# A graph kernel that takes its edge weights from a second sort in place of counts and lookups

## The edit

A second word is packed for each edge, keyed by destination, relation and source, and sorted by the same network, which is now a class that runs twice. In the second order the edges of one destination and relation lie side by side. The first and the last position of each run are spread over the run by prefix maxima and suffix minima (11 doublings along the row, then 7 across the partitions), and the weight of an edge is the reciprocal of their difference plus one. The counting and the lookup are gone. The degrees come from a 65th column of ones in the first pass. The edges are loaded in rows of 1650 on 125 partitions, one transfer each, and the weights' load moves from SyncE's queue to ScalarE's. Of the first table, 8 pairs are made ahead of the first sort, 8 between the sorts and 9 behind the second one, in the program order of TensorE and ScalarE. The passes use the edges in the second order; the adjacency still uses the first. The sorter's own steps are those of the kernel before; the decoding of the first order is too, without the list of block owners.

```diff
+class Sorter:
+    def run(self, linker, words=None):
...
+    def load(self):
+        c, v = self.c, self.c.nc.vector
+        keyv, othv, relv = (t[:, 0:LW] for t in self.tmp[0:3])
+        with c.stage("loadedges") as (block,):
+            @block.vector
+            def _(dve):
+                v.memset(keyv, PADNODE).then_inc(self.filled, 1)
+                v.memset(othv, PADNODE - 2).then_inc(self.filled, 1)
+                v.memset(relv, R).then_inc(self.filled, 1)
             @block.sync
             def _(sp):
-                sp.wait_ge(filled, len(self.sources) + 1)
-                for dst_sb, src_dram in self.sources:
-                    sp.dma_start(dst_sb[0:P - 1, :],
-                                 src_dram[0:(P - 1) * EC].rearrange("(p c) -> p c", c=EC)).then_inc(loaded, 16)
-                    sp.dma_start(dst_sb[P - 1:P, 0:ETAIL],
-                                 src_dram[(P - 1) * EC:E].rearrange("(p c) -> p c", p=1)).then_inc(loaded, 16)
...
+                for n, (to, src) in enumerate(((keyv, self.key), (othv, self.other), (relv, self.relation))):
+                    sp.wait_ge(self.filled, n + 1)
+                    sp.dma_start(to[0:LP, :], src.rearrange("(p c) -> p c", c=LW)).then_inc(self.loaded, 16)
...
+    def pack(self, sb):
+                link(v.scalar_tensor_tensor(field, keyv, float(RB), relv, ALU.mult, ALU.add))
+                link(v.tensor_scalar(field, field, float(-QMID), None, ALU.add))
+                self.signed(link, words[:, 0:LW], field, flag, fieldi, othv)
...
+    def by_group(self, sb):
+        sorter.run(self.linker, words)
...
+                self.numbers(link, q, t, spare, i0, order)
+                link(v.tensor_tensor(a[:, 1:COLS], q[:, 1:COLS], q[:, 0:COLS - 1], ALU.not_equal))
+                link(v.tensor_tensor(a[:, 0:1], q[:, 0:1], carry[:, 0:1], ALU.not_equal))
+                link(v.tensor_copy(b[:, 0:COLS - 1], a[:, 1:COLS]))
+                link(v.tensor_tensor(b[:, COLS - 1:COLS], q[:, COLS - 1:COLS], carry[:, 1:2], ALU.not_equal))
+                dve.wait_ge(placed, 1)
+                link(v.tensor_tensor(a, a, at[:, :], ALU.mult))
+                link(v.tensor_scalar(b, b, -FAR, FAR, ALU.mult, ALU.add))
+                link(v.tensor_tensor(b, b, at[:, :], ALU.add))
+                starts, ends = (a, first), (b, last)
+                for n in range(FREE):
+                    w = 1 << n
+                    have, give = starts[n % 2], starts[1 - n % 2]
+                    link(v.tensor_tensor(give[:, w:COLS], have[:, w:COLS], have[:, 0:COLS - w], ALU.max))
+                    link(v.tensor_copy(give[:, 0:w], have[:, 0:w]))
+                    have, give = ends[n % 2], ends[1 - n % 2]
+                    link(v.tensor_tensor(give[:, 0:COLS - w], have[:, 0:COLS - w], have[:, w:COLS], ALU.min))
+                    link(v.tensor_copy(give[:, COLS - w:COLS], have[:, COLS - w:COLS]))
+                start, end = starts[FREE % 2], ends[FREE % 2]
+                link(v.tensor_copy(edge[:, 0:1], start[:, COLS - 1:COLS]))
+                v.tensor_copy(edge[:, 1:2], end[:, 0:1]).then_inc(edged, 1)
...
+                link(v.tensor_scalar(start, start, carry[:, 0:1], None, ALU.max))
+                link(v.tensor_scalar(end, end, carry[:, 1:2], 1.0, ALU.min, ALU.add))
+                v.tensor_tensor(end, end, start, ALU.subtract).then_inc(counted, 1)
+                dve.wait_ge(sorter.lifted, turn_of(TOP, 1, False))
...
+                link(v.reciprocal(out.weight[:, :], out.weight[:, :]))
+                dve.wait_ge(self.ownerin, 16)
...
+                pe.wait_ge(counted, 1)
+                end = (tmp[1][:, :].bitcast(fp32), ping[1][:, :])[FREE % 2]
+                for g in range(GROUPS):
+                    last = nc.tensor.transpose(quad[:, g * P:(g + 1) * P], end[:, g * P:(g + 1) * P], c.ident[:, :])
+                last.then_inc(flipped, 1)
...
-        rows = sb(f"{name}_rows", [P, 2, GRP, width], fp32)
+        rows = sb(f"{name}_rows", [P, 2, GRP, width + 1], fp32)
...
-                    o.link(nc.vector.tensor_tensor(at, at, c.bank[4 + h][:, u * width:(u + 1) * width].rearrange(
+                    o.link(nc.vector.tensor_tensor(at, at, c.bank[4 + h][:, u * (width + 1):(u + 1) * (width + 1)].rearrange(
...
+            nc.vector.memset(rows[:, :, :, width:width + 1], 1.0)
...
-                if lo == 0:
-                    for h in range(2):
-                        sp.dma_start(self.w[h * D:(h + 1) * D, :].rearrange("d (r k) -> d r k", k=D),
-                                     self.weight.rearrange("r d k -> d r k")).then_inc(weights, 16)
...
+                if lo == 0:
+                    for h in range(2):
+                        act.dma_start(self.w[h * D:(h + 1) * D, :].rearrange("d (r k) -> d r k", k=D),
+                                      self.weight.rearrange("r d k -> d r k")).then_inc(weights, 16)
...
-def relation_weights(c, edges, counts):
...
+                    if l == 0:
+                        link(v.tensor_scalar(invdeg[:, :], acc[:, 0:NB, D], 1.0, None, ALU.max))
+                        link(v.reciprocal(invdeg[:, :], invdeg[:, :]))
 
...
-                        table = RelationTable(c, "rtable0", xall, L0_W[0], ytab, sb)
-                        by_dst.load(ping, work)
-                        table.run(0, 8)
-                        by_dst.run(ping, words, work)
-                        table.run(8, PAIRED)
...
-                        relation_weights(c, to_dst, counts)
...
+                orders = Orders(c, sb, dst, src, relation, dst_owners, tile_rows, chunk_ends, to_dst)
+                table = RelationTable(c, "rtable0", xall, L0_W[0], ytab, sb)
+                orders.load()
+                table.run(0, 8)
+                orders.pack(sb)
+                orders.by_tile(sb)
+                table.run(8, 16)
+                orders.by_group(sb)
+                table.run(16, PAIRED)
             with ExitStack() as tmp:
```

More of the change, by code:

```diff
@@ L194, in turn_of @@
     return 2 + 4 * (k - FREE - 1) + (0 if back else 2) + h + 1
[L197 to L219, removed]
+LW = 1650
@@ new lines, with __init__ @@
+LP = E // LW
+assert LP * LW == E and LP <= P and LW >= EC
+QBASE = 1024
+QMID = PADNODE * RB // 2
+QLOW = 13
+FAR = float(1 << 20)
+class Sorter:
+    def __init__(self, c, name, ping):
+        self.c, self.name, self.ping = c, name, ping
+        with c.stage(name, "sorted", "turned", "lifted") as (block, *sems):
+            self.sort, self.turned, self.lifted = sems
+    def run(self, linker, words=None):
+        c, nc, v, ping = self.c, self.c.nc, self.c.nc.vector, self.ping
+        quad, sort, turned, lifted = c.quad, self.sort, self.turned, self.lifted
+        last_turn = TOP if words is not None else TOP - 1
+        with c.stage(f"{self.name}run") as (block,):
@@ L221, in _, with after @@
             @block.vector
             def _(dve):
[L223 to L226, removed]
+                n = 0
+                done, lift, cur = [0, 0], [0, 0], [0, 0]
+                def after(halves):
+                    if max(lift[h] for h in halves):
+                        dve.wait_ge(lifted, max(lift[h] for h in halves))
+                    if max(done[h] for h in halves):
+                        dve.wait_ge(sort, max(done[h] for h in halves))
@@ new lines, in stage @@
+                def stage(halves, bit):
+                    nonlocal n
+                    lo, hi = HALF * halves[0], HALF * (halves[-1] + 1)
+                    have, give = (ping[cur[halves[0]] ^ t][:, lo:hi].rearrange("p (n t w) -> p n t w", t=2, w=1 << bit)
+                                  for t in range(2))
+                    after(halves)
+                    v.tensor_tensor(give[:, :, 0, :], have[:, :, 0, :], have[:, :, 1, :], ALU.min).then_inc(sort, 1)
+                    v.tensor_tensor(give[:, :, 1, :], have[:, :, 0, :], have[:, :, 1, :], ALU.max).then_inc(sort, 1)
+                    n += 2
+                    for h in halves:
+                        done[h], lift[h], cur[h] = n, 0, cur[h] ^ 1
@@ new lines, in flip @@
+                def flip(k):
+                    nonlocal n
+                    tile = ping[cur[0]]
+                    after((0, 1))
+                    if k < FREE - 1:
+                        q = tile[:, :].rearrange("p (n q w) -> p n q w", q=4, w=1 << k)[:, :, 1:3, :]
+                        v.tensor_scalar(q, q, -1.0, None, ALU.mult).then_inc(sort, 1)
+                        n += 1
+                    else:
+                        for h, s in enumerate((1.0, -1.0)):
+                            q = tile[:, h * HALF:(h + 1) * HALF]
+                            v.tensor_scalar(q, q, c.oddrow[:, 0:1], s, ALU.mult, ALU.mult).then_inc(sort, 1)
+                        n += 2
+                    done[:] = n, n
@@ new lines, in turn @@
+                def turn(k, h, back):
+                    lift[h], cur[h] = turn_of(k, h, back), cur[h] ^ 1
```

(211 more changed lines are left out.)

510 lines of the change are left out of this document (161 added, 349 removed).

## The computation

```python
def _rgcn_conv(x, src, dst, edge_type, W_r, W_root, b):
    seg = dst * r + edge_type
    agg = segment_sum(x[src], seg, n * r).reshape(n, r, d)
    cnt = segment_sum(ones, seg, n * r).reshape(n, r, 1)
    mean = agg / maximum(cnt, 1.0)
    return einsum('nrd,rdk->nk', mean, W_r) + x @ W_root + b
```

## Where the time went without the edit

| what | before |
|---|---|
| time, median of 3 runs | 15240.79 us (15223.32 to 15278.52) |
| time of the profiled execution | 15313.56 us |
| span of the profiled execution | 15311.7 us |
| mean granted TensorE clock | 0.691 |
| VectorE busy | 10538.9 us (69%) |
| TensorE busy | 9848.7 us (64%) |
| ScalarE busy | 4226.7 us (28%) |
| GpSimd busy | 3770.8 us (25%) |
| DMA | 2007.87 MB, mean 131 GB/s |

### Its profile

The page is one execution under the profiler, slowest core; times in us unless marked ns, Lnnn a source line. Parts: engine busy times, 40 slices in busy tenths (PEclk is TensorE's granted clock), DMA queues, the critical chain, the costliest instruction groups (busy, mean ns, idle before and its releaser), DMA issues. The chain is left out here.

```text
span 15311.7 us, 191957 instructions
## 1 busy us (share of the span) xinstructions
PE 9848.7 (64%) x36395; PEld 5916.4 (39%) x36396; DVE 10538.9 (69%) x16294; ACT 4226.7 (28%) x5923; POOL 3770.8 (25%) x3692
## 2 busy tenths in 40 slices
PE   3271388566666668666666694666665666667988
PEld 1131288455555544555555233222222222222333
DVE  6927766677777731777777306999998999996021
ACT  2140022111111125111111001666655566665000
POOL 0000000077777721777777000000000000000000
PEclk8575555555555558555555795888888888889999
DMA  2030000055555555555555792444443544444856
GB/s 105 21 169 0 0 0 0 20 131 141 140 141 139 141 109 237 140 140 140 139 140 136 155 283 64 145 141 141 142 132 113 151 140 141 142 136 145 299 204 245
DMA packets 1927196, 2007.87 MB, mean 131 GB/s; under 512 B 248160, under 2 KB 1657184, under 8 KB 1889185
## 3 DMA queue, kind: packets, MB, share of 16 engines
q1 hardware_dynamic: 1199426, 1607.29, 34.2%
q10 hardware_dynamic: 616320, 280.77, 6.4%
q0 software_dynamic: 111200, 116.88, 5.6%
HBM read 1230.58 MB, written 773.47 MB: 131 GB/s over the span
## 5 line engine op out<-in xcount | busy, mean ns | idle before, releaser
L550 POOL DMA_INDIRECT rpass_G<-relation_products,rpass_ib x3424 | 3653.7, 1067 | 1104.8 <-issue 1000.1
L640 PE MATMUL bank<-rpass_rows,rpass_onehot 128*128 128x64 f32 x6848 | 1490.8, 408 | 1155.3 <-DVE rpass_rows L599 1150.6
L640 PEld LDWEIGHTS bank<-rpass_rows,rpass_onehot 128*128 128x128 f32 x6848 | 1417.7, 315 | 1255.1 <-issue 1255.1
L1856 PE MATMUL bank<-gatasums_L,gata_tab 128*65 128x448 f32 x2744 | 1345.4, 643 | 731.7 <-DVE gatasums_L L1695 729.4
L1856 PE MATMUL bank<-gatbsums_L,gatb_tab 128*65 128x448 f32 x2744 | 1355.3, 647 | 715.4 <-DVE gatbsums_L L1695 714.3
L900 ACT ACTIVATE adj_turned<-quad 128x512 f32<-128x512 f32 x856 | 464.5, 595 | 4333.1 <-PE bank L889 4279.0
L868 DVE SCALAR_TENSOR_TENSOR adj_tile<-adj_tile,adj_keep,quad 128x128 f32<-128x128 f32 x3424 | 1186.3, 346 | 455.0 <-DVE adj_tile L868 53.0
L889 PE MATMUL quad<-ident,adj_tile 128*128 128x128 f32 x3424 | 840.8, 427 | 518.5 <-DVE adj_tile L868 518.5
L1856 PEld LDWEIGHTS bank<-gatasums_L,gata_tab 128*65 128x65 f32 x2744 | 410.1, 160 | 1649.3 <-DVE gatasums_L L1695 1060.5
L1856 PEld LDWEIGHTS bank<-gatbsums_L,gatb_tab 128*65 128x65 f32 x2744 | 411.6, 161 | 1641.9 <-DVE gatbsums_L L1695 1047.7
L889 PEld LDWEIGHTS quad<-ident,adj_tile 128*128 128x128 f32 x3424 | 671.4, 223 | 596.7 <-issue 580.5
(11 more groups left out here) (393 smaller groups left out, 15746.5 us busy)
## 6 DMA issues: line engine op xcount, KB each, us to landing
adjacency<-adj_tile SPq DMA_DIRECT2D x4280, 64.0 KB
adjacency_turned<-adj_turned ACTq DMA_DIRECT2D x4280, 64.0 KB
sagepass_rows<-adjacency SPq DMA_DIRECT2D x98, 1792.0 KB, 6.9
gatasums_first<-adjacency SPq DMA_DIRECT2D x343, 448.0 KB, 3.6
gatasums_again<-adjacency SPq DMA_DIRECT2D x343, 448.0 KB, 3.4
gatbsums_first<-adjacency SPq DMA_DIRECT2D x343, 448.0 KB, 3.6
gatbsums_again<-adjacency SPq DMA_DIRECT2D x343, 448.0 KB, 3.4
sagepass_rows<-adjacency SPq DMA_DIRECT2D x98, 1344.0 KB, 6.2
```

What stands on the lines that cost most here:

```text
L550: nc.gpsimd.indirect_dma_start(G[:, h, k, :], None, table, bass.IndirectOffsetOnAxis(ap=ib[:, slot, h * GRP + k:h * GRP + k + 1], axis=0)) ...
L640: last = nc.tensor.matmul(c.bank[4 + h][:, u * width:(u + 1) * width], onehot[:, h, k, :], rows[:, h, k, :], start=k % UNIT == 0, stop=k % ...
L1856: last = nc.tensor.matmul(c.bank[4 + 2 * h + half][0:HW, 0:HSTRIP], tab[:, k, h * HW:(h + 1) * HW], L[:, u % LRING, half * HSTRIP:(half + ...
```

## On the chip

The edit saved 10.0% of the run time.

| what | before | after |
|---|---|---|
| time, median of 4 runs | 15259.66 us (15223.32 to 15279.65) | 13741.16 us (13694.58 to 13758.51) |
| time of the profiled execution | 15313.56 us | 13753.84 us |
| span of the profiled execution | 15311.7 us | 13752.0 us |
| mean granted TensorE clock | 0.691 | 0.713 |

The ratio is 0.9003 (95% interval 0.8971 to 0.9034): 1518.5 us less by the medians.

A forecast was written before the change was run, and what follows sets the result against it. VectorE's order was taken to bound the stretch before the adjacency preparation, ending about 1380 instead of 2896 us: 15241 less 1516 is 13725, plus 15 for the passes, 13740 us; 8 times in 10 within 13620 to 13900.

The forecast's parts named there:

- The stretch ahead of the adjacency preparation: From the start to 2896 us, nearly all set by VectorE's order; claimed to end about 1380, 1516 us earlier.
- The second sort at the price of the first: Added on VectorE after the first order's decoding: 447 us at most, ending at 1125 us.
- The run ends: Added on VectorE after sorting: about 36 full-width passes at 2.29 us, with narrow steps and reciprocals about 120 us.
- The loads: Start of the kernel: three one-row loads hold VectorE's first instruction back to 113.9 us; removing them saves an estimated 70.
- The packing, with its wait for TensorE: Before the first sort: 136 us before, 26 of it waiting; second word adds about 25; packing ends at 190.
- The last wait: Before the adjacency preparation: 17 late table blocks take about 168 us, 35 beside VectorE's last work; table done about 1380.
- The passes, said to hardly move: Edge passes after the adjacency preparation: 65th column costs VectorE nothing the rows show; 15 us added for the passes.
- strongest risk: In the edge passes: destination order makes each gather group 3.6 us later over 428 groups, about 15260 us; slower 0.03.

## Review

### Why the prediction was right

The time came out at 13741 us, where 13740 was forecast. The sum was right to a few per cent in its large terms, the sorts, the run ends and the counting; the closeness beyond that is chance. The stretch ahead of the adjacency preparation ended at 1410.6 us, 31 later than the 1380 forecast. Outside it the time fell by 33 us by the medians, where 15 more were forecast, and the median of the kernel before is 15260 in the comparison, where the sum started from 15241. These misses cancel: 31 late, 48 early (33 and 15), 19 late.

**The main cause.** In the kernel before 1860 of the stretch's 2896 us went into counting runs with one-hot products and looking the counts up. The forecast had VectorE's order set nearly all of the stretch; in the lookup VectorE also waited for TensorE, which was busy for 941 of 1067 us at a granted clock of 0.50. Both stages went whole, so this did not change the sum. In their place stand a second sort of 446 us and 119 us for the ends of the runs and the decoding. Put back on the second order, with all else of the change kept and the run ends left out, the counting and lookup cost 1853 us and the kernel took 15478 us, more than the 15302 of the kernel before on the same chip (one run each). So the gain is theirs, and the other parts of the change do no more than pay for a part of the second sort.

**The second sort at the price of the first, at most 447 us: right.** It took 446.0. It starts on VectorE with phases along the row that need no TensorE, so the 16 table blocks before it in TensorE's order were through at 812 us, and its first turn came at 858. With those blocks moved behind it, it took 445.7 us, no shorter.

**The run ends, about 120 us from 36 passes at 2.29 us: right.** They took 118.6 with the decoding, and a two-operand pass of full width took 2.29 us after too. Two misses cancel inside: the 36 passes were 82 us of the forecast, where 33 passes, many of them narrower, took 70, and the rest, such as one-operand passes and a reciprocal of 10.85 us, was 38 us of the forecast and 49 measured.

**The loads: right in size, wrong in reason.** The forecast of 70 us rested on the one-row transfers; the saving was 67.8. But with one-row transfers still there and the 127 rows cut into 112 and 15, VectorE began at 35.4 us, earlier than at 46.1. It was the 127-row transfers that were slow: 26 GB/s while they ran, with the 16 DMA engines busy for 0.06 of the time, against about 125 GB/s and 0.32 in the 125-row ones. The Trainium skill, "DMA: Bandwidth & Descriptors", section "Why a DMA increments its semaphore by 16 and not by 1", says that a transfer is spread over the largest number of engines up to 16 that divides the slowest dimension of both its sides, one engine for 127 partitions; by that rule 125 gets five, and the trace agrees, with the work of about one engine and of about five and a rate near five times as high. The issue rows had misled: in the timeline of the kernel before the issue of a one-row transfer of 6 KB lasts 30.65 us, and that was read as its own time, while the 127 rows ahead of it were still moving; with these cut into 112 and 15 the issue of the same one row lasts 0.25 us.

**The packing, with its wait for TensorE: mis-sized by 5 us.** The sum gave the packing 150 us: 136 before and 25 for the second word are 161, so some 11 of the 26 us wait for the sums of the block counts were taken off, without a reason given. The packing took 155.4. The wait was 28.9 us in the profiled execution and 3.3 to 16.3 us in the four runs with other edits; the packing without it took 126.5, 17 more than the 109.4 before, where 25 were forecast. The wait goes with the table's first 16 blocks, ahead of that product in TensorE's order, which took 152 us here and 127 to 140 in those four. A product took 897 ns until 126 us and 509 after; with all the late table blocks moved behind the second sort the slow products ended at 78 us, and the wait was the shortest of all. These two durations also stand behind the second sort, at a granted clock of about 0.5 and of 1.00; but the profile gives 1.00 for this early stretch throughout, so that it was the clock is not shown.

**The last wait: mis-sized by 22 us.** The last 17 blocks were priced at 168 us, from 33 blocks in 326 us, of which 35 were to run beside VectorE's last work, so about 135 were expected to show; 156.7 did. In that execution the blocks took 171 us, near the price. But they ran beside VectorE for 22 us and not for 35, from the first product at 1231.6 us to the end of the reciprocals at 1254.0, and 8 us more passed from the last product at 1402.3 to VectorE's next instruction at 1410.6. That the price held is luck, for a block has no constant price. At a granted clock of 0.53 and 0.56 85 and 100 products passed in 60 us, at 1.00 158 in 54 us, in the same execution, so the price depends on how soon the clock rises after the second sort. In the last 275 us of that sort TensorE was busy for 54.5 us at a granted clock of 0.50. In the profiled execution of the kernel after the 17 blocks ran at a mean clock of 0.69; at 0.81, with three transfers for each edge array, the wait was 130.9 us, and at 0.88, with the first order in the passes, 119.7, so the forecast 135 lies inside what the same wait does from one execution to another. With all 33 blocks there, the wait grew by 74 us and not by the 158 that the flat price gives, and the clock was up sooner in that run, at a mean of 0.94 over the blocks. The Trainium skill, "TensorE: Matmul & The Clock Gate", section "What's actually happening", says that the throttled state is the default and that activity releases it; the trace agrees, with a low clock first and 1.00 later, but it stayed low through 120 us of products in one execution and rose within the first 60 in another.

**The passes, said to hardly move: right.** The forecast added 15 us for the passes and named as its strongest risk that gathers in an order by destination come later. With the first order put back into the passes they took 2411.8 and 2412.8 us, inside the range of the eight passes on the second one (2408.9 to 2419.2), so the risk did not show. What is left between the 1485.6 us of the stretch and the 1518.5 of the medians is 33 us. The runs don't split it, but its size lies within what the granted clock does to one unchanged stage: the second layer's table, the same 980 products, took 368 us at a clock of 0.93 and 447 at 0.76. Between the two profiled executions 74 us are left: 26 are that table (419 us before, 393 after), 24 the two passes, which were shorter after for a reason that no run shows, and the rest was not followed.

### What to carry to other kernels

Grouped weights or counts can be had from an order: where a sort is already there, a second run of it costs what the first one's rows say, and the ends of equal runs cost a known number of full-width passes, against one-hot products that touch each edge many times. Price such an exchange stage by stage from measured durations of the engine whose order sets the stage, and look for work of other engines that can run behind phases which don't need them. A price for a TensorE product taken from one execution holds for that execution's granted clock. A transfer's rate in the DMA view says more than the issue row in front of the next wait.

### What the runs showed of the hardware

One and the same stage differed by a fifth between executions, and its time went with TensorE's granted clock. The windows by stage for the second layer's table products, first with the counting and lookup put back ahead of it, then with each edge array loaded by three transfers:
```profile
5861.00:6229.00 368.00, 361.64 (x979) 186.92 (x980) 0.93 0.66 278
```
```profile
4075.00:4522.00 447.00, 439.64 (x980) 220.18 (x979) 0.76 0.54 229
```
Both have 980 products behind a pass at a mean clock of 0.54 and 0.53, and no edit in which the two kernels differ touches this stage. In the other four executions it took 382 us at 0.89, 393 at 0.87, 417 at 0.82 and 419 at 0.81. Time multiplied by clock is 339 to 342 us in all six, so the work in clock cycles stayed the same; why the clock rose sooner in some executions is not shown.
